# Head norm taken on numerators over centred values, with the scaling one batch later, turned heads behind the head matmuls, and masked keys by DMA

## The chip, the cores and the metric

One core of one Trainium2 chip runs the whole kernel. The metric is the device time of one execution in microseconds (us). Three runs of the kernel before took 177.91, 179.33 and 177.76 us, so the median is 177.91 us.

## The reference

Eight sequences of 256 tokens with 128 channels pass through one gated linear attention block (8 heads of 16 channels) and one mixture-of-experts block. Everything is float32.

```python
def xattn(q, k, v):                        # q = layernorm(x), k = v = ctx
    ig, fg = gate_in @ igate_w.T + igate_b, gate_in @ fgate_w.T + fgate_b
    F = cumsum(log_sigmoid(fg))
    log_D = where(tril, F[s] - F[t] + ig[t], -inf);  m = max_t(log_D)
    C = (q @ k.T / sqrt(16)) * exp(log_D - m)
    n = maximum(abs(sum_t(C)), exp(-m))
    h = (C / (n + 1e-6)) @ v
    return (h - mean(h)) / sqrt(var(h) + 1e-5) * norm_w      # over the 16 channels of a head
x = x + xattn(layernorm(x), ctx, ctx)
y = layernorm(x)
gate = top-4 of softmax(y @ router_w.T) over 16 experts
x = x + shared_down(gelu(shared_up(y))) + sum_e gate_e * down_e(gelu(up_e(y)))
```

The division by `n + 1e-6` is the same for all 16 channels of a head. With N the undivided numerator, den = n + 1e-6, N centred over the 16 channels and S the sum of its squares, the head norm equals N / sqrt(S / 16 + 1e-5 * den * den). Centring N over the channels is the same as centring v over the channels before the product. These two identities are what the changed kernel uses.

## The kernel before, in words

The work runs through 55 **slots**, numbered v from 0. Each engine has its own hand-written list of what it does in each slot, and takes its list strictly in order; semaphores tie the lists together. Slots 0 to 15 are the attention: slot v works on unit u = v, which is one batch (b = u // 2) and four of the eight heads. Two batches make a pair (i = v // 4), and r = v % 4 says which slot of a pair it is. From slot 16 on the 36 expert chunks follow.

One unit passes through these steps:

- `exponents(u)`, TensorE (L819, L823): log decays into the PSUM tile pE. `decay(u)`, ScalarE (L592): their exponential into D. `causal(u)`, GpSimd (L425): the causal mask on D.
- `products(u)`, TensorE (L842): q times k into pQK, 16 small matmuls. There is one pQK, so it waits for C of the unit before.
- `weigh(u)`, VectorE (L1160): C = pQK * D. In what follows C(u) is this instruction; it closes the loop, as the next products wait for it.
- `heads(u-1)`, TensorE (L872, L874, L877), one slot later: C times values plus a state term into pH. `take_heads`, ScalarE (L599): pH to hT.
- `turn_heads`, TensorE (L888): once per batch both units of hT are transposed into the PSUM tile pT, 16 numerators and a normalizer for each token and head. There is one pT.
- The head norm of a batch: `normalizers` and `centre_heads` on VectorE (L1179, L1182, L1185, L1187, L1193, L1196, L1200), `square_heads` on ScalarE (L603), `head_variance` on VectorE (L1208), `head_rstd` on ScalarE (L609, L612), `finish` on GpSimd (L434, L439, L444), which ends with the residual x1. pT is free for the next batch as soon as L1193 has read it.

Keys are needed twice, once for even and once for odd heads, with the other heads' rows zero: `split_keys(i)` on GpSimd (L417) multiplies ctxT by a 0/1 column `parity`, two instructions for each pair. `values(i)` on GpSimd (L407) copies the context rows into vx. Both stand in slot r = 1 for the next pair; pairs 0 and 1 are done ahead of slot 0. In slot r = 0 the next pair's queries are normalized and turned (L540, L777), in r = 1 its gates are computed (L787, L791, L557 to L565), in r = 2 the rows of the decays (`gate_rows`, VectorE, L1108 to L1131, with `high_rows` and `row_factors` on ScalarE, L574 to L585), in r = 3 they are turned and read (L802, L805, L1137, L1139, L1151).

SyncE issues the loads: for each pair x, ctxT and ctx_sb (L356, L357, L359), the expert weights (L363, L364) between the third and the fourth pair.

The head norm of the last batch (7) has a chain of its own: its variance goes to GpSimd, which raises it to the power -1/2 (L450, L453) in slot 18 and then finishes it. x1 of batch 7 opens the second norm and the routing of the last pair.

In the lists as they were, this is the part of TensorE's slot that the change reorders:

```python
if v % 2 == 1 and 3 <= v < UNITS:
    turn_heads(v - 3)
    turn_heads(v - 2)
if r == 1 and i + 1 < PAIRS:
    gates(i + 1)
...
if 1 <= v <= UNITS:
    heads(v - 1)
if v + 1 < UNITS:
    products(v + 1)
```

Of the kernel before, what the change touches and what calls it, by code (L numbers as in the profile page):

```python
# [32 lines left out]
LOWEST = -3.0e38  # L33

# [18 lines left out]
N_NEG, N_MAX, N_EPS, N_INV, N_SCALED, N_SUM, N_CENTRED, N_VAR, NORM_STEPS = 1, 2, 3, 4, 5, 6, 7, 8, 8  # L53
# [3 lines left out]
def build(nc, x, ctx_rows, ctx_cols, consts, up_w, down_w, out):  # L57
    with ExitStack() as stack:
# [25 lines left out]
        parity = sb("parity", [P, 2])  # L84
# [40 lines left out]
        nrm3 = sb("nrm3", [P, 16])  # L125
        rinv = sb("rinv", [P, 16])
        h = sb("h", [P, 16, HD])
        hsum = sb("hsum", [P, 16])
        hc = sb("hc", [P, 2, 16, HD])
        hsq = sb("hsq", [P, 16, HD])  # L130
# [3 lines left out]
        y1 = sb("y1", [P, 16, HD])  # L134
        y2 = sb("y2", [P, 16, HD])
        x1 = x_sb
# [36 lines left out]
        eps_head = sb("eps_head", [P, 1])  # L173
# [45 lines left out]
        last_head_var = sem("last_head_var")  # L219
        yT_rest = sem("yT_rest")  # L220
        qT_in_psum = sem("qT_in_psum")
        qT_ready = sem("qT_ready")
        parity_ready = sem("parity_ready")
        keys_ready = sem("keys_ready")
# [124 lines left out]
        def _(sp):  # L349
# [50 lines left out]
        def _(pool):  # L400
            def values(i):

                t = slice(i * PTILES, (i + 1) * PTILES)
                pool.wait_ge(ctx_loaded[i], 16)
                if i >= 2:
                    pool.wait_ge(hT_in_psum, 4 * (i - 1))
                nc.gpsimd.tensor_copy(vx[:, i % 2, :, :, 0:HD],  # L407
                                      ctx_sb[:, t, :].rearrange("p t (h d) -> p t h d", d=HD)).then_inc(vx_ready, 1)

            def split_keys(i):  # L410

                pool.wait_ge(ctxT_loaded[i], 16)
                if i == 0:
                    pool.wait_ge(parity_ready, 1)
                cols = slice(i * PTOK, (i + 1) * PTOK)
                for e in range(2):
                    last = nc.gpsimd.tensor_scalar(keys[:, e, cols], ctxT[:, cols], parity[:, e:e + 1], None,  # L417
                                                   ALU.mult)
                last.then_inc(keys_ready, 1)

# [1033 lines left out]
```

## Time and profile before

| what | value |
|---|---|
| median of three runs | 177.91 us |
| the profiled execution, whole | 177.85 us |
| its span, first to last instruction | 175.8 us |
| TensorE busy | 153.6 us (87%) |
| VectorE busy | 114.8 us (65%) |
| ScalarE busy | 112.2 us (64%) |
| GpSimd busy | 110.1 us (63%) |
| mean granted TensorE clock | 0.97 |

The span and the whole execution differ by 2.05 us that lie around the instructions. The shares of busy time are averages over a loading phase, an attention phase (slots 0 to 15, about 20 to 103 us) and an expert phase. Line numbers such as L1160 are those of the kernel before.

### The profile page before, as it was taken

How to read it: one execution, taken by the hardware profiler on the slowest of the kernel's cores; microseconds unless marked ns; L12 is line 12 of the kernel's file. 1: busy time of each engine (PE TensorE's matmuls, PEld its weight loads, DVE VectorE, ACT ScalarE, POOL GpSimd, SP SyncE). 2: the span in 40 equal slices, each digit the busy share in tenths (PEclk: the TensorE clock that was granted, in tenths of full speed). 3: DMA queues.
4: the chain of work that ended last, by engine and by line, in shares of the span. 5: the costliest groups of instructions: out<-in, count | busy, mean ns of one | idle time of the engine just before them, and what ended most of it. 6: DMA issues, size and time to landing. Idle time of an engine off the chain costs nothing.

```text
span 175.8 us, 3375 instructions
## 1 busy us (share of the span) xinstructions
PE 153.6 (87%) x1111; PEld 110.3 (63%) x1111; DVE 114.8 (65%) x334; ACT 112.2 (64%) x236; POOL 110.1 (63%) x108
## 2 busy tenths in 40 slices
PE   6489799989798897997996997988996999999992
PEld 3135576767656666765875664746784788887840
DVE  1626763599679996899879998852339633643611
ACT  2335664855667648885764558719798877877811
POOL 5191397112279190793999929956792797987920
PEclk9969957999999999999999999999999999999999
DMA  4999000000000000000000000000000495796012
GB/s 163 251 342 340 15 0 4 2 0 4 2 0 4 0 0 4 0 0 2 6 4 0 0 2 4 2 0 0 0 4 5 130 233 124 197 231 174 27 33 60
DMA packets 9744, 10.40 MB, mean 59 GB/s; under 512 B 608, under 2 KB 6752, under 8 KB 9728
## 3 DMA queue, kind: packets, MB, share of 16 engines
q1 hardware_dynamic: 9584, 9.64, 20.6%
q10 hardware_dynamic: 144, 0.56, 0.8%
q8 instruction: 9, 0.15, 0.4%
q14 instruction: 7, 0.06, 0.1%
HBM read 9.08 MB, written 1.11 MB: 58 GB/s over the span
## 4 chain that ended last, share of the span: by engine, by line
PE 42%; POOL 20%; DVE 17%; issue 10%; ACT 7%; DMA 3%; DVEq 0%; POOLq 0%; ACTq 0%
POOL D L425 5%; POOL keys L417 4%; DMA x_sb<-x 3%; PE pQK L842 2%; PE pE L956 2%; POOL y L439 2%; PE pE L958 2%; PE pE L957 2%; POOL x_sb L444 2%; DVE C L1160 2%; PE pT L984 2%; PE pT L986 2%; PE pT L985 2%; POOL y L434 2%; PE pH L984 2%
## 5 line engine op out<-in xcount | busy, mean ns | idle before, releaser
L425 POOL TENSOR_SCALAR_AFFINE_SELECT D<-D 128x1024 f32<-128x1024 f32 x16 | 18.0, 1127 | 32.6 <-ACT D L592 32.6
L1160 DVE TENSOR_TENSOR C<-pQK,D 128x1024 f32<-128x1024 f32 x16 | 19.4, 1213 | 8.4 <-PE pQK L842 5.2
L842 PE MATMUL pQK<-qT,keys 32*128 32x128 f32 x256 | 19.5, 292 | 1.6 <-POOL keys L417 0.8
L679 ACT ACTIVATE sel<-spares 128x512 fp32r<-128x512 f32 x29 | 18.2, 626 | 4.2 <-PE pH L986 2.2
L842 PEld LDWEIGHTS pQK<-qT,keys 32*128 32x128 f32 x256 | 16.5, 194 | 5.7 <-issue 5.7
L1297 DVE TENSOR_TENSOR spares<-pQK,spares 128x512 f32<-128x512 f32 x16 | 10.9, 683 | 11.9 <-PE pQK L939 6.0
L592 ACT ACTIVATE D<-pE 128x1024 f32<-128x1024 f32 x16 | 16.2, 1013 | 3.4 <-PE pE L823 3.4
L417 POOL TENSOR_SCALAR keys<-ctxT,parity 128x512 f32<-128x512 f32 x8 | 14.2, 1778 | 5.2 <-DVE parity L1323 5.2
L480 POOL TENSOR_TENSOR Mst<-spares,sel 128x512 fp32r<-128x512 f32 x10 | 13.0, 1301 | 5.7 <-ACT sel L679 5.7
L480 POOL TENSOR_TENSOR Gst<-spares,sel 128x512 fp32r<-128x512 f32 x10 | 12.9, 1293 | 3.1 <-ACT sel L679 2.8
L819 PE MATMUL pE<-sel,Gst 128*128 128x256 f32 x64 | 12.2, 315 | 2.7 <-DVE Gst L1123 2.5
L819 PEld LDWEIGHTS pE<-sel,Gst 128*128 128x128 f32 x64 | 9.0, 197 | 5.0 <-DVE Gst L1123 4.0
L480 POOL TENSOR_TENSOR sel<-spares,sel 128x512 fp32r<-128x512 f32 x9 | 11.6, 1290 | 0.1
L823 PE MATMUL pE<-Mst,sel 128*128 128x256 f32 x64 | 10.8, 293 | 0.4 <-DVE Mst L1127 0.4
L956 PE MATMUL pE<-x2hi,up_hi 128*128 128x512 f32 x24 | 10.6, 443 | 0.0
L599 ACT ACTIVATE hT<-pH 128x256 f32<-128x256 f32 x16 | 6.1, 380 | 6.1 <-PE pH L877 6.0
L623 ACT ACTIVATE x2hat<-x_sb,shift,rstd 128x128 f32<-128x128 f32 x16 | 6.8, 485 | 4.7 <-DVE shift L1228 4.7
L823 PEld LDWEIGHTS pE<-Mst,sel 128*128 128x128 f32 x64 | 9.1, 197 | 0.6 <-DVE Mst L1127 0.6
L958 PE MATMUL pE<-x2hi,up_lo 128*128 128x512 f32 x24 | 9.4, 393 | 0.0
L957 PE MATMUL pE<-x2lo,up_hi 128*128 128x512 f32 x24 | 9.4, 393 | 0.0
L1297 DVE TENSOR_TENSOR spares<-pQK,keys 128x512 f32<-128x512 f32 x8 | 5.5, 691 | 6.0 <-ACT pQK L669 6.0
L874 PE MATMUL pH<-qdec,state 128*128 128x128 f32 x32 | 7.8, 326 | 0.0
(183 smaller groups left out, 408.2 us busy)
## 6 DMA issues: line engine op xcount, KB each, us to landing
keys<-gate_rows_hbm SPq DMA_DIRECT2D x8, 256.0 KB, 5.8
x_sb<-x SPq DMA_DIRECT2D x4, 256.0 KB, 7.3
ctxT<-ctx_cols SPq DMA_DIRECT2D x4, 256.0 KB, 7.7
ctx_sb<-ctx_rows SPq DMA_DIRECT2D x4, 256.0 KB, 7.1
D<-gate_rows_hbm SPq DMA_DIRECT2D x4, 256.0 KB, 4.7
C<-gate_rows_hbm SPq DMA_DIRECT2D x4, 256.0 KB, 6.7
out<-spares SPq DMA_DIRECT2D x3, 256.0 KB, 6.3
up_sb<-up_w SPq DMA_DIRECT2D x1, 576.0 KB, 7.0
```

The costliest lines, as they stand in the source:

```text
L417: last = nc.gpsimd.tensor_scalar(keys[:, e, cols], ctxT[:, cols], parity[:, e:e + 1], None, ALU.mult)
L425: nc.gpsimd.affine_select(out=d, in_=d, pattern=[[0, UHEADS * TILES], [1, P]], compare_op=ALU.is_ge, fill=0.0, base=0, channel_multiplier= ...
L480: nc.gpsimd.tensor_tensor(gact_lo[n % 3], gact[n % 4], gact_hi[n % 3].bitcast(F32), ALU.subtract).then_inc(gact_lo_ready, 1)
L592: nc.scalar.activation(D[:, u % 2, :, :, :].rearrange("p h k s -> p (h k s)"), pE[:, :, :, :].rearrange("p h k s -> p (h k s)"), ACT.Exp). ...
L679: nc.scalar.activation(gact_hi[n % 3], gact[n % 4], ACT.Copy).then_inc(gact_hi_ready, 1)
L819: nc.tensor.matmul(pE[:, 2 * half:2 * half + 2, k, :], Gst[:, i % 2, k * P:(k + 1) * P], sel[:, r:r + 2, :], start=(k == 0), stop=False, s ...
L823: last = nc.tensor.matmul(pE[:, j, :, :], sel[:, bb * HEADS + q * UHEADS + j, :], Mst[:, i % 2, :], start=False, stop=True, skip_group_che ...
L842: last = nc.tensor.matmul(pQK[:, 2 * group + e, k, :], keys[rows, e, a + k * P:a + (k + 1) * P], qT[rows, i % 2, t:t + P], start=True, sto ...
L956: nc.tensor.matmul(up_bank(n), up_hi[:, w], x2hi[:, t], start=True, stop=False)
L957: nc.tensor.matmul(up_bank(n), up_hi[:, w], x2lo[:, t], start=False, stop=False)
L1160: nc.vector.tensor_tensor(C[:, u % 2, :, :, :].rearrange(flat), pQK[:, :, :, :].rearrange(flat), D[:, u % 2, :, :, :].rearrange(flat), ALU ...
L1297: nc.vector.tensor_tensor(gact[n % 4], spread_bank(n), other, ALU.mult).then_inc(gact_ready, 1)
```

## The change

- **Values.** `values` leaves GpSimd. VectorE sums the 16 channels of each context head (`sum_values`) and writes the centred values into vx (`centre_values`), pair 0 ahead of `gate_rows(0)`, the sum of pair 1 ahead of `read_rows(0)`, its centring in slot 1, both for pairs 2 and 3 at the end of slots 5 and 9.
- **Head norm.** Of VectorE's seven instructions the two that form max(|n|, floor) stay. ScalarE squares the numerators straight from pT and, as a 17th column, the normalizer times a constant plus a constant (so that the sum of the 17 columns is S + 16e-5 den^2). VectorE's `head_variance` sums 17 columns, and the new `scale_heads` multiplies pT by the result. GpSimd's `finish` keeps two of three instructions.
- **Order.** `scale_heads(b)` stands on VectorE in slot 2b+5, right behind C; `turn_heads` of the next batch waits for it, as it frees pT. `turn_heads` moves behind `heads` in odd slots, and in slot 16 behind `logits(1)`, `up(1)` and `turn_gate(0)`. `square_heads(b)` moves to slot 2b+4, right behind `decay` on ScalarE. The power for batch 7 moves from slot 18 to slot 16 on GpSimd; its `scale_heads` is at the end of slot 18 on VectorE.
- **Keys.** `split_keys` and `parity` go. GpSimd fills keys with zeros at the start, in two memsets, and SyncE loads the rows of each head from memory, 8 transfers of 16 partitions by 512 columns for each pair. Those of pair 0 stand ahead of the loads of pair 1, those of pair 1 ahead of the weights.
- `read_rows` takes a minimum with 1e18 where it copied, so that the square of the floor stays finite.

```diff
+            def load_keys(i):
+                sp.wait_ge(keys_zeroed, min(i, 1) + 1)
+                cols = slice(i * PTOK, (i + 1) * PTOK)
+                for head in range(HEADS):
+                    rows = slice(head * HD, (head + 1) * HD)
+                    sp.dma_start(keys[rows, head % 2, cols], ctx_cols[rows, cols]).then_inc(keys_loaded[i], 16)
-            for i in range(3):
-                load_pair(i)
+            load_pair(0)
+            load_keys(0)
+            load_pair(1)
+            load_keys(1)
             sp.dma_start(up_sb[:, :], up_w).then_inc(weights_loaded, 16)
             sp.dma_start(down_sb[:, :, :], down_w).then_inc(weights_loaded, 16)
-            load_pair(3)
+            for i in range(2, PAIRS):
+                load_pair(i)
+                load_keys(i)
...
             def finish(b):
-                pool.wait_ge(hrstd_ready, b + 1)
+                pool.wait_ge(heads_scaled, b + 1)
                 if b:
                     pool.wait_ge(x1_ready, b)
-                nc.gpsimd.tensor_tensor(y1[:, :, :], hc[:, b % 2, :, :],
-                                        hrstd[:, b % 2, :].unsqueeze(2).to_broadcast([P, 16, HD]),
-                                        ALU.mult).then_inc(out_steps, 1)
...
+            nc.gpsimd.memset(keys[:, :, 0:PTOK], 0.0).then_inc(keys_zeroed, 1)
...
+            nc.gpsimd.memset(keys[:, :, PTOK:], 0.0).then_inc(keys_zeroed, 1)
-            split_keys(0)
-            values(0)
             causal(0)
-            values(1)
-            split_keys(1)
...
             def square_heads(b):
-                act_e.wait_ge(norm_steps, NORM_STEPS * b + N_CENTRED)
-                nc.scalar.activation(hsq[:, :, :], hc[:, b % 2, :, :], ACT.Square).then_inc(squared, 1)
+                act_e.wait_ge(norm_steps, NORM_STEPS * b + N_MAX)
+                nc.scalar.activation(hsq[:, :, 0:HD], pT[:, :].rearrange("p (n v) -> p n v", v=VW)[:, :, 0:HD], ACT.Square)
+                nc.scalar.activation(hsq[:, :, HD], nrm2[:, :], ACT.Square, scale=(HD * EPS_HEAD) ** 0.5,
+                                     bias=eps_den[:, :]).then_inc(squared, 1)
...
             def turn_heads(u):
                 if q == 0 and b:
-                    pe.wait_ge(norm_steps, NORM_STEPS * (b - 1) + N_SCALED)
+                    pe.wait_ge(heads_scaled, b)
...
-                if v % 2 == 1 and 3 <= v < UNITS:
-                    turn_heads(v - 3)
-                    turn_heads(v - 2)
                 if r == 1 and i + 1 < PAIRS:
                     gates(i + 1)
...
                     heads(v - 1)
+                if v % 2 == 1 and 3 <= v < UNITS:
+                    turn_heads(v - 3)
+                    turn_heads(v - 2)
                 if v + 1 < UNITS:
                     products(v + 1)
...
+            def sum_values(i):
+                dve.wait_ge(ctx_loaded[i], 16)
+                nc.vector.tensor_reduce(vsum[:, :], ctx_sb[:, i * PTILES:(i + 1) * PTILES, :].rearrange(
+                    "p t (h d) -> p (t h) d", d=HD), AX.X, ALU.add).then_inc(values_summed, 1)
+            def centre_values(i):
+                dve.wait_ge(values_summed, i + 1)
+                if i >= 2:
+                    dve.wait_ge(hT_in_psum, 4 * (i - 1))
+                nc.vector.scalar_tensor_tensor(
+                    out=vx[:, i % 2, :, :, 0:HD].rearrange("p t h d -> p (t h) d"),
+                    in0=vsum[:, :].unsqueeze(2).to_broadcast([P, PTILES * HEADS, HD]), scalar=-1.0 / HD,
+                    in1=ctx_sb[:, t, :].rearrange("p t (h d) -> p (t h) d", d=HD), op0=ALU.mult, op1=ALU.add
+                    ).then_inc(vx_ready, 1)
...
-                nc.vector.tensor_scalar(nrm3[:, :], nrm2[:, :], EPS_NORMALIZER, None, ALU.add).then_inc(norm_steps, 1)
-                nc.vector.reciprocal(rinv[:, :], nrm3[:, :]).then_inc(norm_steps, 1)
-                nc.vector.tensor_tensor(h[:, :, :], hp[:, :, 0:HD], rinv[:, :].unsqueeze(2).to_broadcast([P, 16, HD]),
-                                        ALU.mult).then_inc(norm_steps, 1)
-                nc.vector.tensor_reduce(hsum[:, :], h[:, :, :], AX.X, ALU.add).then_inc(norm_steps, 1)
-                nc.vector.scalar_tensor_tensor(out=hc[:, b % 2, :, :],
-                                               in0=hsum[:, :].unsqueeze(2).to_broadcast([P, 16, HD]),
-                                               scalar=-1.0 / HD, in1=h[:, :, :], op0=ALU.mult,
-                                               op1=ALU.add).then_inc(norm_steps, 1)
+            def scale_heads(b):
+                dve.wait_ge(hrstd_ready, b + 1)
+                if b >= 2:
+                    dve.wait_ge(x1_ready, b - 1)
+                nc.vector.tensor_tensor(y1[:, b % 2, :, :], hp[:, :, 0:HD],
+                                        hrstd[:, b % 2, :].unsqueeze(2).to_broadcast([P, 16, HD]), ALU.mult
+                                        ).then_inc(heads_scaled, 1)
```

## Rows read from the trace of the kernel before

**Rows 1.** Busy time by stretch: length; PE, PEld, DVE, ACT, POOL; granted clock, DMA, GB/s.

```profile
36.00:108.00 72.00, 63.40 (x668) 46.34 (x665) 63.18 (x174) 46.80 (x109) 44.71 (x48) 1.00 0.01 2
...
124.00:168.00 44.00, 42.19 (x198) 33.57 (x196) 23.13 (x65) 35.41 (x65) 35.65 (x29) 1.00 0.48 116
```

**Rows 2.** Groups by line: busy us, mean ns of one, idle before and who ended it.

```profile
L417 POOL TENSOR_SCALAR keys<-ctxT,parity 128x512 f32<-128x512 f32 x8 | 14.2, 1778 | 5.2 <-DVE parity L1323 5.2
...
L1297 DVE TENSOR_TENSOR spares<-pQK,spares 128x512 f32<-128x512 f32 x16 | 10.9, 683 | 11.9 <-PE pQK L939 6.0 <-ACT spares L669 5.8
...
L434 POOL TENSOR_TENSOR y<-hc,hrstd 128x256 f32<-128x256 f32 x8 | 5.5, 685 | 0.3 <-ACT hrstd L612 0.2
...
L1200 DVE SCALAR_TENSOR_TENSOR hc<-hsum,h 128x256 f32<-128x256 f32 x8 | 4.8, 598 | 0.3
...
L1193 DVE TENSOR_TENSOR h<-pT,rinv 128x256 f32<-128x256 f32 x8 | 3.4, 423 | 0.2
L1196 DVE TENSOR_REDUCE hsum<-h 128x16 f32<-128x256 f32 x8 | 3.4, 420 | 0.3
L603 ACT ACTIVATE hsq<-hc 128x256 f32<-128x256 f32 x8 | 3.3, 412 | 4.9 <-DVE hc L1200 4.9
...
L1187 DVE RECIPROCAL rinv<-nrm 128x16 f32<-128x16 f32 x8 | 2.0, 253 | 0.3
L1185 DVE TENSOR_SCALAR nrm<-nrm 128x16 f32<-128x16 f32 x8 | 2.0, 247 | 0.3
```

**Rows 3.** Instructions in order of time, start and length in us: slots 2 and 3.

```profile
32.48 1.23 DVE L1160 TENSOR_TENSOR C<-pQK,D 128x1024 f32<-128x1024 f32 x1 [4.21 <-PE pQK L842]
...
34.71 1.30 POOL L425 TENSOR_SCALAR_AFFINE_SELECT D<-D 128x1024 f32<-128x1024 f32 x1 [4.37 <-ACT D L592]
35.09 1.46 DVE L1119 TENSOR_TENSOR_SCAN Mrow<-Grow 16x256 f32<-16x256 f32 x1
...
38.28 1.20 DVE L1160 TENSOR_TENSOR C<-pQK,D 128x1024 f32<-128x1024 f32 x1
```

**Rows 4.** The same view, slots 5 to 7.

```profile
52.83 1.23 DVE L1160 TENSOR_TENSOR C<-pQK,D 128x1024 f32<-128x1024 f32 x1 [0.60 <-PE pQK L842]
...
58.88 0.60 PE L888 MATMUL pT<-cst,hT 128*128 128x128 f32 x4
...
59.20 1.20 DVE L1160 TENSOR_TENSOR C<-pQK,D 128x1024 f32<-128x1024 f32 x1
...
63.56 1.22 DVE L1160 TENSOR_TENSOR C<-pQK,D 128x1024 f32<-128x1024 f32 x1
```

**Rows 5.** The same view, slots 10 to 15.

```profile
73.73 1.22 DVE L1160 TENSOR_TENSOR C<-pQK,D 128x1024 f32<-128x1024 f32 x1 [0.42 <-PE pQK L842]
...
79.67 1.19 DVE L1130 TENSOR_TENSOR FM<-Frow,Mrow 16x256 f32<-16x256 f32 x1
...
81.51 1.20 DVE L1160 TENSOR_TENSOR C<-pQK,D 128x1024 f32<-128x1024 f32 x1
...
83.39 0.21 ACT L612 ACTIVATE hrstd<-hln 128x16 f32<-128x16 f32 x1
...
87.06 1.22 DVE L1160 TENSOR_TENSOR C<-pQK,D 128x1024 f32<-128x1024 f32 x1 [0.65 <-POOL D L425]
...
99.98 1.21 DVE L1160 TENSOR_TENSOR C<-pQK,D 128x1024 f32<-128x1024 f32 x1
```

**Rows 6.** The same view: the first products, a load's issue, the last batch's power.

```profile
13.23 1.16 PE L842 MATMUL pQK<-qT,keys 32*128 32x128 f32 x16 [0.83 <-POOL keys L417]
...
2.84 0.51 SPq L357 DMA_DIRECT2D ctxT<-ctx_cols  x1
5.12 2.36 SPq L357 DMA_DIRECT2D ctxT<-ctx_cols  x1
...
110.31 2.92 POOL L453 TENSOR_TENSOR hrstd<-hln,power 128x16 f32<-128x16 f32 x1
```

**Rows 7.** The page's list of DMA issues: count, KB each, median us from issue to landing.

```profile
x_sb<-x SPq DMA_DIRECT2D x4, 256.0 KB, 7.3
```

More of the change, by code:

```diff
@@ L33 @@
 LOWEST = -3.0e38
+DEN_MOST = 1e18
 F32 = mybir.dt.float32
@@ L124, in build @@
         nrm2 = sb("nrm2", [P, 16])
[L125 to L130, printed above, removed]
+        hsq = sb("hsq", [P, 16, HD + 1])
         hvar = sb("hvar", [P, 2, 16])
@@ L133, in build @@
         hrstd = sb("hrstd", [P, 2, 16])
-        y1 = sb("y1", [P, 16, HD])
+        y1 = sb("y1", [P, 2, 16, HD])
         y2 = sb("y2", [P, 16, HD])
+        vsum = sb("vsum", [P, PTILES * HEADS])
         x1 = x_sb
@@ L219, in build @@
         last_head_var = sem("last_head_var")
+        heads_scaled = sem("heads_scaled")
+        values_summed = sem("values_summed")
         yT_rest = sem("yT_rest")
@@ L222, in build @@
         qT_ready = sem("qT_ready")
-        parity_ready = sem("parity_ready")
-        keys_ready = sem("keys_ready")
+        keys_zeroed = sem("keys_zeroed")
+        keys_loaded = [sem(f"keys_loaded{i}") for i in range(PAIRS)]
         gates_in_psum = sem("gates_in_psum")
@@ L400, in _ @@
         def _(pool):
[L401 to L419, printed above, removed]
             def causal(u):
@@ L501, in _ @@
                     finish(LAST - 1)
+                if v == UNITS:
+                    last_head_rstd()
                 if v == LAST_FINISH:
-                    last_head_rstd()
                     finish(LAST)
@@ L506, in _ @@
                     finish((v - 5) // 2)
-                if r == 1 and 1 <= i and i + 1 < PAIRS:
-                    values(i + 1)
-                    split_keys(i + 1)
                 for j in range(PAIRS):
@@ L713, in _ @@
                     decay(v + 1)
+                if v % 2 == 0 and 4 <= v < UNITS:
+                    square_heads((v - 4) // 2)
                 for j in range(PAIRS):
@@ L738, in _ @@
                     first_rstd(i + 2)
-                if v % 2 == 1 and 3 <= v < UNITS - 1:
-                    square_heads((v - 3) // 2)
                 for j in range(2, PAIRS):
@@ L977, in down @@
                     pe.wait_ge(hT_ready, UNITS)
-                    pe.wait_ge(norm_steps, NORM_STEPS * LAST + N_SCALED)
+                    if g % 2:
+                        pe.wait_ge(heads_scaled, BATCH)
                     if g >= 2:
@@ L1061, in _ @@
                     turn_gate(0)
+                    turn_heads(UNITS - 2)
+                    turn_heads(UNITS - 1)
                     up(2)
@@ L1175, in normalizers @@
                 dve.wait_ge(h_in_psum, 2 * b + 2)
+                if b:
+                    dve.wait_ge(squared, b)
                 nrm_rows = nrm[:, :].rearrange("p (k h) -> p k h", k=TILES)
@@ L1330, in _ @@
             nc.vector.tensor_copy(esel[:, :, :], const("selcol").unsqueeze(2).to_broadcast([P, EXPERTS, HID]))
+            sum_values(0)
+            centre_values(0)
             dve.wait_ge(pool_consts, 1)
@@ L1333, in _ @@
             first_stats(1)
+            sum_values(1)
             read_rows(0)
@@ L1345, in _ @@
                     head_variance(LAST - 1)
+                    router_differences(1)
+                    scale_heads(LAST - 1)
+                    low_gate(0)
                     normalizers(LAST)
-                    router_differences(1)
-                    centre_heads(LAST)
-                    low_gate(0)
                     weigh_experts(0)
@@ L1353, in _ @@
                     weigh(v)
+                if v % 2 == 1 and 5 <= v < UNITS:
+                    scale_heads((v - 5) // 2)
                 if 0 < n < NCHUNK and n % CHUNKS < CHUNKS - 1:
@@ L1381, in _ @@
                     first_stats(i + 2)
+                if r == 1 and i + 1 < PAIRS:
+                    if i:
+                        sum_values(i + 1)
+                    centre_values(i + 1)
+                if v == LAST_FINISH:
+                    scale_heads(LAST)
                 for j in range(PAIRS):
```

53 lines of the change are left out of this document (20 added, 33 removed).

## The prediction, written before the changed kernel was run

> **What bounds the kernel now.** I read the busy time by stretch first, then the groups by line, then the instructions in order of time through the attention. From 36 to 108 us VectorE is busy 63.18 of 72 us, TensorE 63.40, ScalarE 46.80, GpSimd 44.71; from 124 to 168 us TensorE is busy 42.19 of 44 us and VectorE 23.13 [rows 1]. The change touches nothing in that second stretch, so all of its worth must come out of slots 0 to 16. There neither of the two full engines is the bound alone: the loop closes over C, and what sets its next start changes from slot to slot. The reader is to look at the start of C and at its bracket. In slots 2, 5 and 9 C stood idle until TensorE's products came (4.21, 0.60 and 0.42 us), in slot 11 until GpSimd's mask on D (0.65); in slots 6, 7 and 10 it has no bracket, so VectorE came straight from other work [rows 3 to 5]. Slot lengths, from C to C: slot 2 5.80, slot 6 6.37, slot 7 4.36, slots 8 and 9 together 10.17, slot 10 7.78, slot 11 5.55, slots 12 to 14 together 12.92.
>
> Slots 2, 6 and 10 hold the same `gate_rows` work and differ by 2 us. The cause is seen in single instructions: FM over 256 columns took 1.19 us in slot 10, and the scan Mrow 1.46 us in slot 2, where it began inside a GpSimd mask that ended at 36.01 and itself ended 0.54 us later [rows 3, 5]. VectorE instructions are held while GpSimd is at work.
>
> **Work removed and added.** VectorE loses, per batch, 0.247 + 0.253 + 0.423 + 0.420 + 0.598 = 1.94 us [rows 2], in all 15.5 us. It gains `scale_heads`, the twin of L1193, at 0.42 (3.4 us in all), and for each pair a sum and a centring over 512 columns. Neither length is in the trace; from below they are bounded by the same operations at 256 columns (0.420 and 0.598), from above by twice those. I take 0.68 each, the row of 512 columns [rows 2], 5.4 us in all. Net: 6.7 us less of VectorE. GpSimd loses 14.2 us of key splitting, 5.5 us of y1 [rows 2] and the copies of values. Little of this is worth anything by itself, since GpSimd is idle a third of the time; what counts is where it held VectorE or a mask. ScalarE's Square now reads PSUM; its nearest row is the Square from SBUF, 0.41, and the 17th column adds a second instruction, which I put at 0.25 (a VectorE instruction of 16 columns takes 0.25; bounds 0 and another 0.41) [rows 2]. The minimum in place of the copy and the 17th column of the variance cost nothing that can be seen: same shape, and one column in sixteen more.
>
> **The path, slot by slot.** Shifts of the start of C against before:
> - Slots 0 to 4: 0. `sum_values(0)` and `centre_values(0)` lie on VectorE while it waits for the gates. If that cover were gone they would cost 1.4 us.
> - Slot 5: turned heads now come behind `heads(4)`. TensorE does the same work, so products(6) still ends at about 52.8 and starts at 51.6, where the turned heads end. But VectorE is in order: the two normalizer instructions wait until 51.7 for them and have queued behind them `weigh_values` (0.42) and the two new instructions (1.36). 51.7 + 0.45 + 0.42 + 1.36 = 53.93, against 52.83 [rows 2, 4]. **+1.1.** Who waits: C(6), and through it all.
> - Slot 6: without key splitting it should look like slot 2, which still has one mask in its way: 5.80 for 6.37 [rows 3, 4]. **-0.55.**
> - Slot 7: `scale_heads` (0.42) comes behind C, then the turned heads (0.60), then products, where products followed C at once. Before, the path over products, turned rows and their reading had about 0.25 us of slack against VectorE's norm work. **+0.75** [rows 2, 4].
> - Slots 8 and 9: queries, gates and `heads(8)` pass on the start of slot 8 unchanged over ScalarE and TensorE, and the end is that of slot 5 over again. **+1.1.** In slots 4, 8, 12 and 14 the variance waits for a Square that now stands behind `decay`; in 4 and 8 products are later anyway.
> - Slot 10: again 5.80 at best, but Square (0.41) goes ahead of the second norm and of the copies of the decay rows on ScalarE: 6.2 for 7.78 [rows 3, 5]. **-1.6.**
> - Slot 11: `scale_heads(3)` needs the rstd of batch 3, which ScalarE makes behind the row factors and was done at 83.60 [rows 5]. C(11) had ended at 82.7. So 83.60 + 0.42 + 0.60 = 84.6 for products(12), which had followed C at once: 1.75 later, of which C's wait of 0.65 for the mask pays a part. **+1.1.**
> - Slots 12 to 14: y1 no longer stands ahead of a mask (-0.65, about its 0.685); VectorE loses 1.94 and gains 0.42 in slot 13 (-1.5); in slot 14 the exponents, `decay` and the Square follow later products, with the variance and all routing work behind the Square on VectorE (+1.0). **-1.2** [rows 2].
> - Slot 16 and after: the power of 2.92 us is unchanged in the chain of batch 7 [rows 6], y1's 0.685 becomes 0.42, the turned heads come a little later and a Square grows by 0.25. **+0.1.** GpSimd may start the power two slots sooner in its list, but it waited for the variance before.
>
> Sum: 1.1 - 0.55 + 0.75 + 1.1 - 1.6 + 1.1 - 1.2 + 0.1 = **+0.8 us** on the profiled execution's 177.85, which is 0.06 below the median: 178.65, so 178.7. A change of 1%, 1.8 us, is about what a measurement of this kernel can tell from none.
>
> The loads: key transfers put 1 MB more on the queue and 32 issues more on SyncE. An issue took 0.51 us, and 2.36 when the queue was full [rows 6]. Pair 0's eight begin at about 2.3 and end at 6.4. Products(0) waited for keys until 13.23, and idled 0.83 for them [rows 6]. Landing was 7.3 us for 256 KB [rows 7]; 32 KB should be less, so this ends between 7 and 13.7, and I take it as hidden. x of pair 1 comes 4 us later than before and is still ahead of its first use in slot 0. The zeros are written before anyone waits.
>
> **Rivals.**
>
> *VectorE's work is the bound after all.* Then the waits in slots 5, 7, 9 and 14 are not on the path (the queued work finds room while TensorE is busy) and their 1.1 + 0.75 + 1.1 + 1.0 = 3.95 fall away: +0.8 - 3.95 = -3.15, 174.7 us. For it: VectorE's 63.18 of 72 us, and no bracket on C in three of the slots [rows 1, 4, 5]. Against it: TensorE is just as full. Chance 0.27.
>
> *The collisions stay and the handover of pT is paid in full: slower.* The place is slots 10 and 12: masks, y2 and x1 and the splitting of weights stay on GpSimd, and a mask alone stretched Mrow by 0.8 [rows 3]. If they hold `gate_rows`, the centring and D as the key splitting did, the 1.6 of slot 10 and the 0.65 of slot 12 don't come: 0.8 + 2.25 = +3.05, 180.9 us. It decides once VectorE's SBUF work in slot 10 still loses over 1.5 us. Chance 0.24. The Trainium skill says in "SBUF — State Buffer", section "Who interferes with whom", that a VectorE instruction with two SBUF inputs is fully blocked for as long as a GpSimd instruction that reads SBUF runs, and that a reduction never is. By that rule `centre_values` is a new victim where L1196 was none, and the mask, y2 and x1 go on holding VectorE; the stretched FM and Mrow agree with it.
>
> *Keys of pair 0 land late.* One issue of 2.36 among the eight and a landing of 7.3 give 15.5 for 13.23, of which TensorE's filler matmuls behind the products give nothing back; allowing 0.7 for smaller transfers, +1.5 on top of 0.8: 180.2 us. Chance 0.06. The same page, section "Door 1: The DMA port swizzle", measured 104 GB/s for partitions 0 to 15 against 328 for all 128; as an estimate from it the eight transfers of 32 KB take 2.5 us, which would still be in time.
>
> *The forecast*, losses and gains that nearly cancel: chance 0.43.
>
> **How the numbers follow.** The point is the forecast's, 178.7. Low end: 174.7 with 0.27 stands at one side, so the range goes to 174.4, which leaves out about 0.1 (ends of the Square and of the sums: 0.25 to 0.5 us). High end: 180.9 with 0.24, up to 181.3, which leaves out 0.1. Faster than 176.1: 0.24 of the first rival and 0.04 of the forecast, 0.28. Slower than 179.7: 0.20 of the second, 0.04 of the third, 0.07 of the forecast, 0.31. Within 1%: 0.41.
>
> **What would show it.** Right: in slots 5 and 9 VectorE idle before the normalizers until the turned heads, then C without a wait, about 1 us later in its slot; products(8) and products(12) waiting for `scale_heads`; the ln of batch 3's variance still behind the row factors; FM and Mrow near their short lengths in slot 10; slot 6 at about 5.8 us. Wrong: a wait for TensorE before C(6) and C(10), which speaks for the first rival; VectorE instructions of 1 us with 256 columns in slot 10, for the second; TensorE idle on a DMA before products(0), for the third. What could upset all of it is the coupling: every shift moves later masks and copies to other neighbours, so single slots may miss by 0.5 us each way. Also unpriced is a change in TensorE's granted clock.

## The result, and the profile after

The changed kernel takes **184.66 us** (four runs, 184.03 to 185.35) against 178.19 for the kernel before on the same chip: ratio **1.035, 95% interval 1.028 to 1.042**. The forecast was 178.7 and its range ended at 181.3, so it was wrong, and none of the rivals reached the measured time either. The profiled execution took 185.24 us with a span of 183.5, which is 7.7 more than before. Medians here and below are of all runs; ratios leave out runs over 1.5% longer than the fastest of the same kernel, so the two can differ a little.

The page of the changed kernel. Two rows of 40 slices: how busy TensorE was, and the clock it was granted, in tenths of full speed.

```profile
span 183.5 us, 3383 instructions
PE   6497689989796997978999988888996999999992
PEclk9879858999999699995559999999999999999998
```

The same two rows of the kernel before:

```profile
PE   6489799989798897997996997988996999999992
PEclk9969957999999999999999999999999999999999
```

A slice is 4.6 us in the changed kernel and 4.4 in the kernel before. Both kernels have low clock in the first 30 us, while they load. The changed kernel has two stretches more, a short one in slice 14 and a long one in slices 19 to 21. Busy time by stretch of the changed kernel (length; PE, PEld, DVE, ACT, POOL; granted clock, DMA, GB/s), to be read against [rows 1]:

```profile
36.00:108.00 72.00, 64.88 (x620) 47.75 (x616) 47.60 (x127) 43.74 (x106) 27.88 (x30) 0.88 0.01 1
124.00:168.00 44.00, 41.60 (x196) 32.55 (x195) 22.80 (x70) 34.83 (x65) 34.15 (x28) 1.00 0.44 101
```

In the attention VectorE has 47.6 us of work where it had 63.18 and GpSimd 27.9 where it had 44.71, partly because less of the attention falls in the stretch. TensorE is as busy as before, at a clock of 0.88. The stretches one by one:

```profile
56.00:59.00 3.00, 1.58 (x26) 1.13 (x24) 2.87 (x5) 1.39 (x5) 1.09 (x1) 1.00 0.00 0
59.00:63.00 4.00, 3.65 (x26) 2.67 (x26) 3.32 (x8) 2.75 (x7) 0.07 (x1) 0.57 0.00 0
80.00:83.00 3.00, 1.76 (x21) 1.33 (x18) 2.76 (x6) 2.06 (x6) 0.13 (x1) 1.00 0.00 0
83.00:97.00 14.00, 13.44 (x84) 10.28 (x86) 6.78 (x19) 6.37 (x15) 6.66 (x7) 0.51 0.01 2
97.00:108.00 11.00, 10.54 (x128) 7.78 (x128) 8.69 (x35) 6.96 (x19) 6.62 (x8) 1.00 0.01 2
```

Twice the same picture: TensorE works 1.6 or 1.8 of 3 us, and right behind it the clock is at its lower level of 1.2 GHz. In the second low stretch 84 matmuls take 13.44 us; at the full clock 128 take 10.54. A "busy" TensorE hides this completely. The picture alone is no rule, though: the kernel before has stretches like it and keeps its full clock, in them and behind them.

```profile
56.00:59.00 3.00, 1.75 (x22) 1.56 (x19) 2.94 (x7) 1.06 (x3) 1.49 (x2) 1.00 0.00 0
94.00:97.00 3.00, 1.71 (x14) 1.17 (x17) 2.93 (x12) 1.72 (x4) 2.84 (x4) 1.00 0.00 0
```

The starts of C against before (shift, us): C(1) -1.1, C(2) +0.4, C(4) +0.75, C(5) +0.9, C(6) +1.9, C(7) +1.7, C(8) +2.9, C(10) +4.5, C(11) +2.7, C(12) +6.3, C(13) +7.2, C(15) +7.0. Instructions behind these, in order of time:

```profile
23.08 1.09 POOL L415 TENSOR_SCALAR_AFFINE_SELECT D<-D 128x1024 f32<-128x1024 f32 x1 [1.28 <-ACT D L574]
23.13 1.06 DVE L1103 SCALAR_TENSOR_TENSOR shift<-mv,rstd 128x4 f32<-128x4 f32 x1
...
24.22 1.65 ACT L522 ACTIVATE xhat<-x_sb,shift,rstd 128x128 f32<-128x128 f32 x4 [1.21 <-DVE shift L1103]
...
52.72 0.17 DVE L1182 SCALAR_TENSOR_TENSOR nrm<-pT,tokq 128x16 f32<-128x16 f32 x1 [3.11 <-PE pT L871]
...
54.16 0.69 DVE L1092 SCALAR_TENSOR_TENSOR vx<-vsum,ctx_sb 128x512 f32<-128x512 f32 x1
...
54.77 1.22 DVE L1162 TENSOR_TENSOR C<-pQK,D 128x1024 f32<-128x1024 f32 x1
...
82.64 0.74 PE L802 MATMUL pE<-sel,Gst 128*128 128x256 f32 x4 [0.97 <-DVE Gst L1125]
...
86.23 0.42 DVE L1200 TENSOR_TENSOR y<-pT,hrstd 128x256 f32<-128x256 f32 x1 [0.81 <-ACT hrstd L595]
...
86.80 1.09 PE L871 MATMUL pT<-cst,hT 128*128 128x128 f32 x4 [0.56 <-DVE y L1200]
...
87.82 2.08 PE L825 MATMUL pQK<-qT,keys 32*128 32x128 f32 x16
```

The reader is to see three things. In slot 0 an instruction of 4 columns takes 1.06 us because the mask on GpSimd runs beside it, and ScalarE's normalized x of pair 1 begins at 24.22 instead of 23.25. In slot 5 VectorE stands idle 3.11 us for the turned heads and only then does its queued work. In slot 11 TensorE waits for the scaling of batch 3 and then needs 2.08 us for products that took 1.16 [rows 6]. The clock was low before this wait began: the exponents at 82.64 still took 0.74 us, the next ones at 83.22 took 1.12 for 0.64 at the full clock. Ahead of the fall stands the wait for the gate rows, 0.97 us.

### The profile page after: what moved, and what is told of

It is laid out like the page before. It is cut to its first block, busy times and chain, and to the rows that moved or that the text cites. A ratio compares the mean times of both kernels' runs of the same rounds, so it can differ in the third digit from the quotient of the medians.

```text
span 183.5 us, 3383 instructions
## 1 busy us (share of the span) xinstructions
PE 161.1 (88%) x1111; PEld 115.4 (63%) x1111; DVE 106.9 (58%) x309; ACT 113.5 (62%) x244; POOL 90.5 (49%) x90
## 4 chain that ended last, share of the span: by engine, by line
PE 62%; DVE 16%; ACT 10%; issue 6%; DMA 3%; POOL 2%; DVEq 0%; ACTq 0%; POOLq 0%
PE pQK L825 4%; PE pE L802 4%; PE pE L806 3%; ACT xhat L522 3%; PE pE L939 3%; PE pH L770 3%; PE pH L857 3%; PE pT L871 3%; PE pE L941 3%; PE pE L940 3%; DMA x_sb<-x 3%; PE pH L855 2%; DVE C L1162 2%; PE pT L968 2%; PE pH L860 2%
## 5 line engine op out<-in xcount | busy, mean ns | idle before, releaser
L825 PE MATMUL pQK<-qT,keys 32*128 32x128 f32 x256 | 20.4, 302 | 0.1
L825 PEld LDWEIGHTS pQK<-qT,keys 32*128 32x128 f32 x256 | 17.2, 203 | 4.0 <-issue 4.0
L802 PE MATMUL pE<-sel,Gst 128*128 128x256 f32 x64 | 13.2, 333 | 4.7 <-DVE Gst L1125 4.5
L802 PEld LDWEIGHTS pE<-sel,Gst 128*128 128x128 f32 x64 | 9.8, 214 | 7.0 <-DVE Gst L1125 6.0
L806 PE MATMUL pE<-Mst,sel 128*128 128x256 f32 x64 | 12.1, 317 | 0.0
L806 PEld LDWEIGHTS pE<-Mst,sel 128*128 128x128 f32 x64 | 10.3, 222 | 0.0
L857 PE MATMUL pH<-qdec,state 128*128 128x128 f32 x32 | 8.7, 359 | 0.0
L455 POOL TENSOR_TENSOR x2lo<-x2T,x2hi 128x512 fp32r<-128x512 f32 x4 | 5.1, 1271 | 7.1 <-ACT x2hi L618 7.1
```

Source lines behind the costliest of these rows:

```text
L802: nc.tensor.matmul(pE[:, 2 * half:2 * half + 2, k, :], Gst[:, i % 2, k * P:(k + 1) * P], sel[:, r:r + 2, :], start=(k == 0), stop=False, s ...
L806: last = nc.tensor.matmul(pE[:, j, :, :], sel[:, bb * HEADS + q * UHEADS + j, :], Mst[:, i % 2, :], start=False, stop=True, skip_group_che ...
L825: last = nc.tensor.matmul(pQK[:, 2 * group + e, k, :], keys[rows, e, a + k * P:a + (k + 1) * P], qT[rows, i % 2, t:t + P], start=True, sto ...
```

## The experiments

Two theories stood after the result. ORDER: the new order (heads turned ahead of the products, behind a wait for the scaling, with normalizers right behind) lengthens slots 5, 7, 9 and 11. CLOCK: the waits that this order makes for TensorE bring its clock down, and that costs more than the waits. The rival of both is that the new operations or the key transfers cost it. All kernels were measured with the kernel before on their own chip, medians 178.2 to 178.3.

**1 and 2. TensorE kept at work in its old waits: `after_fill`, `before_fill`.** Unused matmuls (fillers) of 512 columns while TensorE waits for the gate rows or for the normalized queries, 14 in the changed kernel (the expectation says 17) and 10 in the kernel before:

```diff
-                pe.wait_ge(split_G, i + 1)
                 if u:
                     pe.wait_ge(exp_done, u)
+                for _ in range(FILL.get(u, 0)):
+                    nc.tensor.matmul(up_bank(0), sel[:, 0, :], selflat[:, 0:512], start=True, stop=True,
+                                     skip_group_check=True)
+                pe.wait_ge(split_G, i + 1)
...
```

> The changed kernel with 17 filler matmuls of 512 columns on TensorE (0.39 us each) in the places where it stood idle: behind the wait for decay and ahead of the wait for the split decay rows in slots 3, 7 and 11 (2, 4 and 3), and ahead of the wait for the normalized queries in slots 0, 4 and 8 (1, 2 and 2); the rest are none. Their results are overwritten. Theory CLOCK: the half clock from 83 to 96.5 us and from 59 to 63 us is worth some 4 us of the loss; with the idle places filled the granted clock is back at 0.96 or more outside the first dip at 22 to 28 us, C(11) to C(12) falls from 9.2 to about 6.7 us, and the time is 179.5 to 181. Rival ORDER: the loss is waits between the lists, the clock is a bystander; the time stays at 184 to 185.5.

> The kernel before with the same kind of fillers (slots 3, 7, 11: 2, 3, 1; slots 4 and 8: 2 each). It has no low clock behind 28 us to give back. Theories CLOCK and ORDER both expect no change beyond the fillers' own overhang, 178 to 179; it says what the fillers cost by themselves. If it is faster by over 1 us, the fillers do something else than hold the clock.

In the kernel before they cost nothing: 178.0 us, ratio 1.000 (0.994 to 1.007). In the changed kernel neither theory's time came. One of four executions took 184.8 us, as without them, at a mean clock of 0.942, and the other three 190.8 to 193.2, at 0.889 to 0.901. Stretches of the changed kernel with fillers:

```profile
60.00:64.00 4.00, 3.35 (x39) 2.65 (x39) 1.76 (x5) 1.92 (x5) 2.29 (x3) 1.00 0.00 0
84.00:85.50 1.50, 0.46 (x4) 0.42 (x4) 0.42 (x1) 1.47 (x5) 1.33 (x2) 1.00 0.00 0
85.50:116.50 31.00, 31.00 (x203) 22.96 (x201) 14.63 (x55) 11.40 (x31) 13.59 (x15) 0.50 0.01 1
```

The fall at 59 us is gone. The other moved behind a wait that had no filler, the handover in slot 11 (the turned heads waiting 1.55 us for the scaling; TensorE busy 0.46 of 1.5 us), and lasted until 116.5. The place of the fall pointed at that wait.

**3. The keys alone: `keys_only`.** The kernel before with the masked keys written as zeros and loaded by transfers, nothing else changed.

> The kernel before with one part of the change alone: keys zeroed by two memsets and loaded by 32 transfers, no key splitting on GpSimd; values, head norm and order as before. By the prediction's terms for slots 6, 10 and 12 (what the key splitting and the late masks cost): 0.55 + 1.6 + 0.65 = 2.8 us less, 175.1. Rival: the mask takes the place of the key splitting as the instruction that holds VectorE (in the changed kernel it held the shift in slot 0 by 0.9 us and Frow in slot 6 by 0.8 us), and most of it does not come: 177 to 178.5.

176.75 us, ratio 0.996 (0.990 to 1.002). Slot 6 lost 0.24 and slot 10 lost 0.75 us, every slot from 2 on but these is as long as before. The gain of freeing VectorE from the key splitting is 1.0 us, not the 2.15 of slots 6 and 10 in the sum. The median lies between the expected 175.1 and its rival's 177 to 178.5, and the interval takes in no change. So the transfers do not cost the 6 us either.

**4. VectorE's queue in slots 5 and 9: `after_early`.** The sums and the centring of the next values ahead of the normalizers:

```diff
+                if r == 1 and i and i + 1 < PAIRS:
+                    sum_values(i + 1)
+                    centre_values(i + 1)
                 if v % 2 == 1 and 3 <= v < UNITS:
                     normalizers((v - 3) // 2)
...
```

> The changed kernel with sum_values and centre_values of pairs 2 and 3 ahead of the normalizers in slots 5 and 9, where VectorE stood idle for 3.1 us, instead of behind them. Theory ORDER, and the prediction's term for these slots: C(6) and C(10) come 1.1 to 1.4 us earlier each, so 2.2 to 2.7 us less at C(10), 182 to 182.5 by the end if the low clock stays as it is. Theory CLOCK alone: the time goes with the length of the low clock, which this may shift either way; if the dip from 83 us goes, 178 to 180.

Slot 5 fell from +1.03 to +0.08 and slot 9 from +1.58 to +0.16: what was queued behind the wait was indeed the price there. The median was 187.6 all the same, above what either theory expected. The profiled execution (188.6) had this, with TensorE never idle and at 1.2 GHz, behind the same handover wait of 1.55 us in slot 11:

```profile
86.00:113.50 27.50, 27.50 (x180) 19.84 (x179) 14.20 (x54) 10.94 (x29) 11.87 (x14) 0.50 0.00 1
```

One of its four executions had a mean clock of 0.959 and took 180.1, the other three 0.895 to 0.914 and 186.6 to 190.2.

**5. A third order: `after_late`.** Heads turned behind the products and the turned rows, and VectorE's normalizers moved to the next slot, right behind C:

```diff
-                if v % 2 == 1 and 3 <= v < UNITS:
-                    turn_heads(v - 3)
-                    turn_heads(v - 2)
                 if v + 1 < UNITS:
                     products(v + 1)
...
+                if v % 2 == 1 and 3 <= v < UNITS:
+                    turn_heads(v - 3)
+                    turn_heads(v - 2)
...
+                if v % 2 == 0 and 4 <= v < UNITS:
+                    normalizers((v - 4) // 2)
...
```

> The changed kernel with the handover eased: in odd slots the heads are turned behind the products of the next unit and the turned rows, and VectorE's normalizers stand one slot later, right behind C of the even slot; the scaling stays where it is, so that TensorE meets its wait for the scaling only when the products of the next unit are issued. ORDER (turning the heads ahead of the products, and the wait for the scaling there, is what lengthened slots 5, 7, 9 and 11): each of these slots gives back about what it gained (1.0, 1.2, 1.5 and 1.0 of 3.6 us), C(15) starts 4 to 5 us earlier than in the changed kernel, and the time is about 180. CLOCK beside ORDER (the lower granted clock of 83 to 97 followed TensorE's idle time at the handover in slot 11): without that idle time slot 11 gives back its whole 3.6 us, slots 12 to 14 another 1 to 2, and the time is 176 to 178.5; granted clock above 0.96. RIVAL (the lower clock has nothing to do with the order of these slots, only with the chip): some 3 us at half clock remain past 80 us, the time stays above 182.

177.65 us, ratio **0.989 (0.981 to 0.996)**: the whole loss is gone. The little more in the ratio rests on three of the six executions, 174.4 to 176.9; the other three took 178.4 to 178.5, as long as the kernel before. Against the kernel before, slots 5, 7 and 9 are now -0.81, -0.19 and -0.76, and slot 11 is +0.62 for +3.61. The profiled execution still had half clock from 83.5 to 90.5 us, with waits of only 0.46, 0.35 and 0.32 in the slot ahead of it, so the fall does not need a long wait (TensorE was busy 2.63 of 3 us from 80 to 83).

**6. The norm without the key transfers: `norm_only`.**

> The changed kernel with the keys split on GpSimd as in the kernel before; the norm, the centred values on VectorE and the order of the turned heads are those of the changed kernel. ORDER (the loss comes with the norm part): slots 5, 7, 9 and 11 are as long as in the changed kernel within 0.4 us, slots 6 and 10 about 0.2 and 0.8 us longer than there (what the keys alone gave), slot 0 is no longer held by the mask behind the removed splitting, and the time is 184.5 to 187. RIVAL KEYS (a good part of the loss comes from the new transfers of the keys or from the mask that now runs in another place): the time falls below 181.5.

187.8 us, ratio 1.052 (1.045 to 1.058). In the profiled execution, one of the longest at 197.2, slots 5, 9 and 11 are +1.27, +1.58 and +3.60, within 0.3 of the changed kernel; slot 7 is at half clock too (+3.3, outside the 0.4 that was expected). The loss lies in the norm part and its order, and the median is somewhat above the expectation.

**7. TensorE kept at work in two places: `after_hold`.** The changed kernel with 3 fillers in the wait for the gate rows ahead of the fall at 83 us, and 12 of 256 columns ahead of the handover in slot 11. The expectation puts both just before the fall; the second stands behind it.

> The changed kernel with TensorE kept at work in two places where it waited, just before its granted clock fell at 83 us: 3 more matmuls of 512 columns in slot 11's wait for the gate rows and 12 of 256 columns ahead of the wait for the scaling in slot 11; their results are not used. CLOCK (the fall at 83 follows TensorE's idle time): no stretch at half clock between 83 and 97 us, slots 11 to 14 give back 3 to 4.5 us together, C(15) starts at about 103, and the time is 180 to 182. RIVAL (the fall comes whatever TensorE does there, and the fillers only add work): the stretch stays at 7 us or more at half clock, the time is 184.5 to 187.

181.89 us, ratio 1.022 (1.016 to 1.028), beside 1.035 for the changed kernel itself. These stretches of it stand against those above:

```profile
80.00:83.00 3.00, 2.52 (x23) 1.88 (x23) 2.87 (x5) 2.47 (x7) 0.65 (x1) 1.00 0.00 0
83.00:97.00 14.00, 13.69 (x124) 10.90 (x124) 9.16 (x27) 7.98 (x22) 7.91 (x8) 0.88 0.01 3
```

15 matmuls were added, and the kernel got faster. Which of the two places counts, this run can't say. Slot 11 is +0.88 instead of +3.61, slots 12 to 14 together +0.41 instead of +0.69, and C(15) starts at 104.50 instead of 106.99. A short fall at 90.5, to 0.55 until 94, remained, and C(15) is 1.5 later than the 103 of the expectation.

**8. The mask of the state first: `after_late2`.** As in 5, and in slots 4, 8 and 12 VectorE masks the state ahead of the normalizers, since `heads` waits for it; the row moments go between the normalizers and the variance.

> The kernel with the later normalizers and turned heads, and in slots 4, 8 and 12 the mask of the state ahead of the normalizers, with the row moments between them and the variance. There the state's mask stood behind 0.36 us of normalizers, and slots 4, 8 and 12 were 0.61, 0.45 and 0.9 us longer than in the kernel before. ORDER: these slots lose 0.3 to 0.5 us each, the time is 175 to 177 (ratio 0.98 to 0.99). RIVAL (ScalarE's squares in front of the taken heads hold these slots, not the mask): the slots stay within 0.15 us, the time is 176.5 to 178.5.

**175.03 us** (174.17 to 175.74), ratio **0.985 (0.979 to 0.991)**: the fastest kernel of this study, faster than both. Slot 4 gave back 0.38 of its 0.61, and slot 12 went from +0.94 to -0.18, part of it because run 5 had half clock in slots 11 and 12; slot 8 got worse (+0.85 for +0.45). Its clock was 0.97 to 0.98 in all six executions. At a clock of 0.970 or 0.971 it took 175.1 to 175.7 where the kernel before took 178.0 or more, so this is order and not only clock.

**9. Fillers in it: `late2_fill`.**

> The same, with TensorE kept at work in its remaining waits (3, 3 and 2 unused matmuls of 512 columns in the waits for the gate rows of slots 3, 7 and 11, and 1, 2 and 2 ahead of the turned rows of x in slots 0, 4 and 8). CLOCK (a lower clock follows TensorE's idle time): no stretch below full clock after 35 us, mean granted clock 0.97 or more, time 173.5 to 175.5. RIVAL (fillers prolong the waits of ScalarE and VectorE, or the fall comes whatever TensorE does): time equal to that of the kernel without fillers or longer, 176 to 178.5.

175.35 us, ratio 0.990 (0.983 to 0.997), slot by slot equal to the kernel without them within 0.1 us. There was no low clock left in the attention to remove, and what remained lies before 30 us. The time is inside the range expected by CLOCK, but so it would be without fillers: the run decides nothing.

**10. The new order with the keys split on GpSimd: `late_split`.**

> The kernel with the later normalizers and turned heads, and the keys split on GpSimd as in the kernel before. If the transfers of the keys bring what they brought alone in the kernel before (about 1 us in slots 6 and 10), this one takes 1 to 1.5 us longer than with the transfers, 178 to 179.5, about as long as the kernel before: the norm part by itself is then worth nothing. RIVAL (in the new order the splitting hides behind other waits): within 0.5 us of the kernel with the transfers, 176.5 to 177.5, and the norm part alone brings about 1 us.

178.14 us, ratio 0.996 (0.990 to 1.002), and 0.989 with the transfers (run 5). In slots 6 and 10 the splitting costs 0.39 and 0.51 us. The norm part alone, in its better order, can't be told from no change; it needs the keys to be worth something. Its twelve executions spread from 175.2 to 186.4, the longest at mean clocks of 0.90, so this order does not keep the clock up in every execution.

**11. One place taken back: `late2_turn11`.** The fastest kernel, with the heads turned ahead of the products in slot 11 alone (the edit against the fastest kernel):

```diff
+                if v == 11:
+                    turn_heads(v - 3)
+                    turn_heads(v - 2)
                 if v + 1 < UNITS:
                     products(v + 1)
```

> The fastest kernel so far with one of its changes taken back in one place: in slot 11 the heads are turned ahead of the products of unit 12 again, so that TensorE waits there for the scaling of batch 3 before it may go on to the products. By the order alone products(12) then start when the scaling (done about 2.4 us after the start of C(11)) and the turned heads (0.66) are through, some 1.5 to 1.8 us later: slot 11 +1.2 to +1.8, time 176.5. CLOCK (TensorE's idle time at this wait is what brought its clock down in the changed kernel at 83 us and in that with fillers at 85.5): in many executions a stretch at half clock begins right behind it, slots 11 to 14 then grow by 4 to 6 us together, and the median is 178.5 to 181. ORDER ALONE: all executions within 1 us of 176.5.

180.71 us (179.60 to 181.62), ratio 1.013 (1.007 to 1.018): **5.7 us for one wait**. Clocks were 0.94 or 0.95 in all six executions. Its instructions and stretches:

```profile
82.27 0.42 DVE L1203 TENSOR_TENSOR y<-pT,hrstd 128x256 f32<-128x256 f32 x1 [0.81 <-ACT hrstd L595]
...
82.84 1.09 PE L871 MATMUL pT<-cst,hT 128*128 128x128 f32 x4 [1.55 <-DVE y L1203]
...
83.86 2.08 PE L825 MATMUL pQK<-qT,keys 32*128 32x128 f32 x16
```

```profile
73.00:82.00 9.00, 7.43 (x82) 5.29 (x78) 7.46 (x14) 7.33 (x19) 3.24 (x5) 1.00 0.00 1
82.50:93.50 11.00, 10.66 (x64) 8.59 (x66) 3.84 (x12) 3.74 (x9) 6.61 (x8) 0.53 0.01 1
```

and the same stretches of the fastest kernel, where TensorE goes straight on to the products:

```profile
73.00:82.00 9.00, 7.82 (x92) 5.81 (x91) 7.30 (x15) 7.57 (x21) 3.32 (x4) 1.00 0.01 3
82.50:93.50 11.00, 10.84 (x122) 8.54 (x121) 8.65 (x32) 6.76 (x17) 9.14 (x11) 1.00 0.01 1
```

TensorE stands 1.55 us, and behind it does 64 matmuls in the time of 122. Slots 9 to 12 of this kernel are -0.92, -0.72, +3.61 and +1.03 against the kernel before; those of the fastest are -0.91, -0.73, -0.25 and -0.18. By the order alone the slot would have grown by 1.2 to 1.8, as the expectation estimates; the rest of its 3.9 is the clock.

**12. The held instruction of slot 0: `late2_shift0`.** The shift for pair 1 ahead of C(0).

> The fastest kernel so far with the shift of x's moments of pair 1 ahead of C(0) instead of behind it. Behind C(0) this instruction of 128x4 took 1.05 us, as long as GpSimd's mask of unit 1 ran, and ScalarE waited for it. If the mask holds it there, it takes 0.15 ahead of C(0), the normalized x of pair 1 is ready 0.6 to 0.9 us earlier, and slots 0 to 2 together are 0.5 to 0.9 us shorter; time 174 to 174.5. RIVAL (the mask then holds the next instruction, the state's mask, and pays nothing back, or C(0) pays 0.15): within 0.3 us of 175.0.

The instruction took 0.15 us there instead of 1.05, and the normalized x began 0.84 us behind the start of C(0) instead of 2.22. The time is 175.97, ratio 0.988 (0.983 to 0.993), not below that of run 8 and outside both expectations. Its profiled execution had a low stretch at 8 to 12 us that run 8's lacked, and C(0) began 1.46 later. Slots 0 to 2 took 16.34 us for run 8's 16.86, but this difference can't be put down to the shift: run 11, whose lists for these slots are those of run 8, took 15.46, with the full clock from 20 to 36 us. The fair comparison is the changed kernel, which starts C(0) within 0.03 us of this one and has its low clock in the same place (0.50 from 24 to 28 us, 0.92 from 28 to 32). It took 16.67. So the shift is worth 0.33 us there, less than the 0.5 to 0.9 expected, and whether that shows in the time can't be told from these runs.

## Why the prediction was wrong, point by point

The sum priced every matmul at TensorE's full clock, and this is the step that failed by most. C(15) was forecast 0.7 late and came 7.0 late. Of the 6.3 us between, 2.5 lie in slot 11, which ran at half clock, 1.9 in slots 12 to 14, of which most of slot 12 did, and 0.9 in slots 0 to 4, which had been put at nothing.

- **Slots 0 to 4, 0 predicted, +0.9 measured.** The step looked for cover for the new VectorE work, which held, and not for two other things. The first is what the removed GpSimd work had kept away: with the copies and the splitting gone, the mask of unit 1 runs sooner and falls on the first shift (1.06 us for 4 columns). Run 12, where the shift takes 0.15 ahead of the mask, shows this as the price of slots 0 to 2, 0.3 us. The second is the turned heads of slot 3, 0.66 us between `heads` and the products. These start 1.89 us behind C(3) for 1.52 before, which makes slot 3 0.37 longer; slot 4's 0.16 was not taken apart. On the held shift the Trainium skill states in "SBUF — State Buffer", section "Who interferes with whom", that a VectorE instruction with two SBUF inputs contends with a GpSimd instruction that reads SBUF. The mask's row agrees. The kernel before has a row that does not, and it decides for that case: the same shift took 0.14 us in the middle of a key splitting that reads SBUF, as far as GpSimd's times, which are rough, can be trusted:

```profile
22.46 1.56 POOL L417 TENSOR_SCALAR keys<-ctxT,parity 128x512 f32<-128x512 f32 x1
23.07 0.14 DVE L1101 SCALAR_TENSOR_TENSOR shift<-mv,rstd 128x4 f32<-128x4 f32 x1
```

  The centring, for which the prediction feared such a hold, was hardly hurt: 0.715 us on average, 0.67 for the sum, against 0.68 each in the sum.
- **Slot 5, +1.1 against +1.03.** Right in size and mechanism; run 4 took it away.
- **Slot 6, -0.55 against -0.22; slot 10, -1.6 against -1.79.** The cause named, key splitting, gave 0.24 and 0.75 alone (run 3). In slot 6 the mask fell on the scan Frow (1.47 us) where it had fallen on Gst (1.18). In slot 10 of the kernel before the splitting stood beside the two scans only, 1.06 us each for 0.68, which makes the 0.76 of run 3. FM's 1.19, the prediction's example, was held by the mask beside it, and Mst's 1.03 stood beside a splitting of weights:

```profile
79.32 1.27 POOL L425 TENSOR_SCALAR_AFFINE_SELECT D<-D 128x1024 f32<-128x1024 f32 x1
```

  In the changed kernel both take 0.41, and the minimum zmin 0.91 for 0.55. That is 0.76 + 0.62 + 0.78 - 0.36 = 1.80, the whole of the slot. Over half of it came from the mask and the weights meeting VectorE elsewhere, so the size of the term was in part luck.
- **Slot 7, +0.75 against +1.21; slots 8 and 9, +1.1 against +1.57.** The handover is there. Part of slot 7 lies in the half clock of 59 to 63; with fillers that removed this fall it was +0.73, the predicted size. Slot 9 is slot 5 again: run 4 took 1.42 of its 1.58 away.
- **Slot 11, +1.1 against +3.61: the largest miss.** The wait was named, with its releaser: the scaling of batch 3 and the turned heads behind it. At the full clock it costs +0.88 (run 7). What was missed is the clock. In the changed kernel it fell at about 83.2 us, behind the wait for the gate rows and ahead of this handover, so the whole slot ran at half clock; in runs 1, 4 and 11 it fell behind the handover's own wait of 1.55 us. The prediction said of the clock that it was unpriced and put no case of its own beside it.
- **Slots 12 to 14, -1.2 against +0.69.** Slot 12 alone is +0.88, most of it at half clock. Slots 13 and 14 ran at the full clock and are -0.61 and +0.42, together -0.19. In run 7, with the clock low only in the first part of slot 12, all three are +0.41. So most of the gain did not come at the full clock either. VectorE's removed work and GpSimd's y1 were counted as time on the path; in the changed kernel C(13) waits for TensorE:

```profile
98.49 1.23 DVE L1162 TENSOR_TENSOR C<-pQK,D 128x1024 f32<-128x1024 f32 x1 [0.46 <-PE pQK L825]
```

- **Slot 16 and after, +0.1 against +0.7**: C(15) is 7.0 late, the span 7.7. This was not taken apart further.
- **Small terms.** The Square of 16 columns took 0.325 (0.25 taken, within its bounds), and the 17 column variance 0.425 for 0.41. The keys of pair 0 came in time: products(0) began at 12.40 and not 13.23, and a transfer of 32 KB landed 3.3 us after its issue (median of all 32):

```profile
keys<-ctx_cols SPq DMA_DIRECT2D x32, 32.0 KB, 3.3
```

- **The rivals.** VectorE's work was not the bound: it stands idle before the normalizers. Collisions that stay would have given 180.9, and their sign was over 1.5 us lost in slot 10; of the row work there only zmin was stretched, 0.91 us for 0.27 in slot 6. As to the 6.3 us, run 7 gives back 3.0 in slots 11 to 14 with the fall at 83 us gone. The rest is the order in slots 3 to 14, the shift of slot 0, and two shorter falls that run 7 kept. How the rest divides between these was not measured.
- **A row misread.** The wait of 4.21 us that the prediction gives to slot 2 is that of C(2), so it ends slot 1; C(3), at 38.28, has none. No term rests on it.

The clock is shown as a cause. Run 11 changes one wait, and a stretch at half clock comes with it; its mean clock is 0.94 to 0.95 in all six executions, where the eighteen of runs 8, 9 and 12 have 0.96 to 0.98. Run 7 fills two waits, and the long stretch goes; its mean clocks are 0.95 to 0.96 for 0.92 to 0.94. Run 1 filled the first of these two and not the second, and there the fall came behind the second.

What stays open is what exactly brings the clock down. The kernel before has a wait of 1.25 us for the gate rows at 56.6 and works only 1.75 and 1.71 of 3 us in the stretches shown above, and keeps its clock; run 5 lost it with TensorE busy 2.63 of 3 us. Whether the idle time or the kind of matmuls around it counts was not separated. Nor is it known what decides how long the low clock lasts (7, 14, 27.5 or 31 us in different executions).

## What to carry to other kernels

When an edit puts a wait of the fullest engine ahead of work that could run, price it twice: by what queues behind it, and by TensorE's clock, for which the forecast needs a case of its own. When a buffer is read one step later than before, put its refill behind all work that does not need it: here that order turned 3.5% slower into 1.1% faster, and 1.5% with VectorE's list reordered once more in slots 4, 8 and 12. And when work is removed from one engine, look at what its neighbours now meet sooner, not only at what they no longer meet.

## What the runs showed of the hardware beyond expectation

- A wait of 1.55 us of TensorE at 81.3 us was followed by about 11 us at a mean clock of 0.53, in a kernel whose clock there was 1.00 without the wait. Adding 15 unused matmuls, in a wait for the gate rows and ahead of such a handover, took a kernel from 1.035 to 1.022 of the time before.
- TensorE can be busy without a break and stay at 1.2 GHz: 27.5 of 27.5 us and 31 of 31 us at clock 0.50.
- A low clock delays the whole loop: products of 1.16 us took 2.08, C came later, and C's consumers again filled TensorE, so that its share of busy time is 88% in the changed kernel and in the fastest one alike.
- Removing a long GpSimd instruction moves its neighbours: with the key splitting gone from the kernel before (run 3), the two scans of slot 10 took 1.37 and 0.68 us for 1.06 each, and Grow 1.13 for 0.41, as the mask and a splitting of weights now ran beside Frow and Grow.
